# A four-layer graph network on one core: edge lists loaded in 112 and 15 rows, and an attention stage that scales straight from PSUM

## The chip, the cores and the metric

The kernel runs on one core of one Trainium2 chip, in one launch. The metric is device time in microseconds: the median of three runs of the kernel before is 4458.48 us (4456.98 to 4460.39). Engines are named as the profile names them: PE is TensorE (PEld its weight load), DVE is VectorE, ACT is ScalarE, POOL is GpSimd, SP is SyncE. A q behind an engine's name is its queue: what the engine's sequencer does itself, such as issuing a transfer or loading registers.

## The reference, cut to what matters

A graph of 6250 nodes with 256 features each and 106250 edges (`src`, `dst`, sorted by `dst`) passes through four layers. Each layer normalises its input, applies a ReLU, runs one message-passing block and adds its result to the input.

```
x = x + linear(concat(h, h[last dst of each src]))                      # layer 0
x = x + layernorm(gelu(mean over (dst, kind) of h[src] @ W_rel + ...))  # layer 1
z = h @ W (4 heads of 64); e = leaky_relu(es[src] + ed[dst])            # layer 2: attention
ex = exp(e - max over dst); out = sum over dst of ex * z[src] / sum over dst of ex
x = x + relu((prelu(sum over dst of m[src]) + h) @ W_post + b)          # layer 3
```

## The kernel before, in words

The program is a row of stages with a barrier between them. Instructions of one engine run in order; engines wait for each other on semaphores alone, and the order on each engine is written out by hand.

**Edge lists.** `last_edges` (the first stage) and `layer1_tables` need the edge arrays in SBUF, 831 edges to a partition. 106250 edges fill 127 partitions (`FULLP`) and 713 places of the last one. SP loads each array by one transfer of 127 rows (L229, L846) and one of a single row (L230, L848), one array after the other on its one queue. `last_edges` packs `dst` and `src` into one word per edge (`pack`, L324), behind the seventh of 28 rounds of one-hot comparisons, and SP stores the packed list (L240). Behind the loads of `last_edges` SP's queue holds the loads of x; behind those of `layer1_tables` it holds the stores of the relation tables (L854).

**`layer1_tables`** multiplies 49 tiles of 128 rows by the weights of all eight relations. For each tile PE transposes the rows and runs 16 matmuls (L1098) into two PSUM halves; ACT copies a half to `o` (L1158) once the store of that half of the tile before has landed, and PE waits for that copy before it writes the half again. Beside this DVE works on the edge lists (from L948), and PE takes part at fixed tiles (`aside`: from tile 10 on, L1107, with the counts of DVE).

**`attention`** goes through 49 groups of 18 items; an item is 128 edges that end in one tile of 128 nodes. While the engines work on group g they prepare group g + 1.

- POOL gathers 128 rows of the node table for each item (L1277) into one of two halves of `G`, which lies in `Hh`. The gathers of group g + 2 in threes wait for the scaling of group g that frees the place.
- ACT builds a selection matrix `S` for each item in two steps (L1315, L1322).
- DVE scales three gathered items by their exponentials (`scale`, L1397: `G` times `r_ex`, 128 x 780), into `gw`. PE multiplies `S` and `gw` (L1572) into one of four PSUM slots, and DVE adds that slot to the sums of the item's tile (`add`, L1407), four items behind the scaling.
- `S` and `gw` have six slots each (`NW`): a scaling waits for the product three items back.
- The number of the tile that an add goes to is a register. DVE loads 18 of them at the head of each group (`row_numbers`, L1619), and then waits for the exponentials (`ex_in`).
- Between the adds, at fixed items, DVE computes the scores of the next group: `score` at item 8 (L1417 on; it waits until all gathers of the next group have landed), the selection of the group after (`select`, L1380), the local scans (L1430, L1431), the carries (L1442, L1443), and the maxima (L1460 to L1463) at item 13. PE turns the scores (`turn`, into the PSUM tensor `pe_t`), the totals and carries (`pm`) and, at item 14, the exponentials (`px`); ACT computes the exponentials and copies the turned ones from `px` to `r_ex` in SBUF (L1340). `rebase` (L1475), behind item 3, scales the sums by a factor that PE puts into `pm` (`facs`).

Layers 1 and 3 sum over edges with the same pattern in `Turns` (gather L1658, selection L1681 or L1684, product L1699, add L1692), which the change does not touch.

## Time and profile before

| | us |
|---|---|
| median of three runs | 4458.48 |
| the profiled execution: its own time | 4453.83 |
| its span (first to last instruction) | 4451.8 |
| busy in the span: PE, DVE, POOL, ACT | 3268.4, 2919.3, 2784.1, 1239.9 |
| `layer1_tables`: first to last matmul of L1098 | 346.9 to 745.1 |
| `attention`: first gather to last add | 1881 to 3115 |

Times inside the trace count from the start of the span. In the profile's lists of instructions (the timeline) a row reads: start, duration, engine, line, operation, the tensor written and the tensors read, shapes, count, and in brackets the engine's idle time before it with what ended it. The granted clock of TensorE is given as a share of full speed: 1.00 is 2.4 GHz, 0.50 is 1.2 GHz.

### The profile page before, as it was taken

Reading aid. Unit: us, or ns where it says so; the run is one execution under the profiler, and the core shown is the slowest. Engines: PE = TensorE matmul, PEld = TensorE weight load, DVE = VectorE, ACT = ScalarE, POOL = GpSimd, SP = SyncE. Lnnn points to the kernel's source line nnn. Section 1 sums busy time; section 2 is a strip of 40 time slices with the busy share of each in tenths; the row PEclk is TensorE's granted clock in tenths of the full one; section 3 lists DMA queues with packets and bytes.
Section 4 is the critical chain, followed back from the end, with each engine's and each line's share of the span. In section 5 each row is a group of like instructions: output and inputs, shape, how many; then the busy total and the mean of one; then the engine's idle time right before and its main releaser. Section 6 shows DMA issues by size and latency. Waiting matters only on the chain. (4 is left out here: it accounts for less than half of the span.)

```text
span 4451.8 us, 62937 instructions
## 1 busy us (share of the span) xinstructions
PE 3268.4 (73%) x10630; PEld 1871.4 (42%) x10631; DVE 2919.3 (66%) x7863; ACT 1239.9 (28%) x3639; POOL 2784.1 (63%) x2875
## 2 busy tenths in 40 slices
PE   3196997777777777657777777777387878778887
PEld 2072443444444444334444444444264443434443
DVE  9674562766666666667777777777845555555555
ACT  0222332222222222245555555554240000000000
POOL 0430303777777777677777777775017777777776
PEclk9998999878887788766766676677697777776767
DMA  2322434333333333344444444442023333333333
GB/s 74 102 71 98 167 153 145 110 111 111 111 111 111 112 111 111 102 125 126 123 127 121 127 122 127 121 129 80 5 71 109 111 110 111 110 111 110 111 111 99
DMA packets 201860, 490.68 MB, mean 110 GB/s; under 512 B 53418, under 2 KB 93470, under 8 KB 201718
## 3 DMA queue, kind: packets, MB, share of 16 engines
q0 software_dynamic: 133616, 366.39, 29.3%
q1 hardware_dynamic: 68102, 122.91, 7.9%
q14 instruction: 115, 0.94, 0.1%
q8 instruction: 27, 0.44, 0.0%
HBM read 408.30 MB, written 86.13 MB: 111 GB/s over the span
## 5 line engine op out<-in xcount | busy, mean ns | idle before, releaser
L1692 DVE TENSOR_TENSOR b_sums<-b_sums,a_ps 128x256 f32 x1764 | 742.3, 421 | 556.7 <-PE a_ps L1699 534.1
L1277 POOL DMA_INDIRECT Hh<-z_t,at_r_idx x882 | 930.5, 1055 | 270.4 <-issue 250.3
L1658 POOL DMA_INDIRECT a_G<-m_t,a_r_idx x882 | 836.4, 948 | 329.3 <-issue 245.8
L1658 POOL DMA_INDIRECT Hh<-rel_t,a_r_idx x882 | 838.2, 950 | 324.8 <-issue 235.2
L1572 PE MATMUL at_ps<-at_gw,at_S 128*128 128x260 f32 x1764 | 821.8, 589 | 186.2 <-DVE b_sums L1407 140.6
L1699 PE MATMUL a_ps<-a_G,a_S 128*128 128x256 f32 x1764 | 790.9, 557 | 225.4 <-DVE a_S L1684 83.9
L1699 PE MATMUL a_ps<-Hh,a_S 128*128 128x256 f32 x1764 | 703.7, 499 | 296.8 <-issue 124.5
L1699 PEld LDWEIGHTS a_ps<-a_G,a_S 128*128 128x128 f32 x1764 | 374.6, 255 | 612.8 <-DVE a_S L1684 271.4
L1699 PEld LDWEIGHTS a_ps<-Hh,a_S 128*128 128x128 f32 x1764 | 340.5, 231 | 610.6 <-issue 270.8
L1572 PEld LDWEIGHTS at_ps<-at_gw,at_S 128*128 128x128 f32 x1764 | 385.4, 270 | 370.7 <-issue 141.4
L1407 DVE TENSOR_TENSOR b_sums<-b_sums,at_ps 128x260 f32 x882 | 372.8, 423 | 103.6 <-DVE b_sums L1407 50.1
L1681 DVE TENSOR_SCALAR a_S<-iota,a_r_dst,a_r_wgt 128x128 f32<-128x128 f32 x882 | 315.5, 358 | 138.0 <-issue 78.9
L1098 PE MATMUL t_psO<-Hh,t_rowsT 128*128 128x512 f32 x784 | 349.4, 599 | 38.4 <-ACT t_o L1158 38.4
L1322 ACT ACTIVATE at_S<-at_tmp,one_c 128x128 f32<-128x128 f32 x882 | 338.8, 389 | 59.2 <-PE at_ps L1572 56.7
L1315 ACT ACTIVATE at_tmp<-iota,at_r_dst 128x128 f32<-128x128 f32 x882 | 337.5, 388 | 0.0
L1397 DVE TENSOR_TENSOR at_gw<-Hh,at_r_ex 128x780 f32<-128x780 f32 x294 | 283.7, 965 | 78.6 <-PE at_ps L1572 78.0
L1684 DVE TENSOR_SCALAR a_S<-iota,a_r_dst 128x128 f32<-128x128 f32 x882 | 260.6, 296 | 92.3 <-PE a_ps L1699 73.4
L1098 PEld LDWEIGHTS t_psO<-Hh,t_rowsT 128*128 128x128 f32 x784 | 146.8, 192 | 206.0 <-issue 205.6
L2004 ACT COPY a_rowsT<-a_psT 128x256 f32<-128x256 f32 x49 | 18.3, 373 | 583.5 <-PE a_psT L2067 583.5
L1158 ACT COPY t_o<-t_psO 128x1024 f32<-128x1024 f32 x98 | 99.2, 1012 | 262.4 <-PE t_psO L1098 219.4
L1668 ACT COPY a_r_dst<-item_dst 128x18 f32 (+1 forms) x98 | 20.2, 206 | 520.5 <-PE a_ps L1699 508.8
L1527 PE MATMUL at_pd<-at_edp,at_sel 128*128 x882 | 147.0, 192 | 10.9 <-DVE at_oh L1381 10.0
(367 smaller groups left out, 3527.9 us busy)
## 6 DMA issues: line engine op xcount, KB each, us to landing
rel_t<-t_o SPq DMA_DIRECT2D x98, 512.0 KB, 2.6
at_drow<-item_ldst_d SPq DMA_DIRECT2D x49, 576.0 KB
Hh<-rel_t,a_r_idx POOLq DMA_INDIRECT x882, 2.8
Hh<-z_t,at_r_idx POOLq DMA_INDIRECT x882
a_G<-m_t,a_r_idx POOLq DMA_INDIRECT x882, 2.8
z_t<-a_o SPq DMA_DIRECT2D x49, 132.0 KB, 1.9
h_d<-Hh SPq DMA_DIRECT2D x5, 1280.0 KB, 5.4
m_t<-m_o SPq DMA_DIRECT2D x50, 128.0 KB, 1.7
```

What stands on the lines that cost most here:

```text
L1098: last = pe.matmul(psO[s][:, a - s * q * D:a - s * q * D + 512], rowsT[:, t % 2, k, :], w[:, k, a:a + 512], start=(k == 0), stop=(k == 1))
L1277: pool.indirect_dma_start(out=G[:, b, k, :], out_offset=None, in_=env["z_t"][:, :], in_offset=bass.IndirectOffsetOnAxis(ap=r_idx[:, b, k:k ...
L1315: act.activation(tmp[:, slot(k, b), :], env["iota"][:, :], ACT.Abs, bias=r_dst[:, b, k:k + 1], scale=-1.0).then_inc(apart, 1)
L1322: act.activation(S[:, k % NW, :], tmp[:, slot(k, b), :], ACT.Relu, bias=env["one_c"][:, 0:1], scale=-1.0).then_inc(built, 1)
L1397: v.tensor_tensor(gw[:, w:w + Q, :].rearrange("p k (h f) -> p k h f", h=H), G[:, b, k:k + Q, 0:WZ].rearrange("p k (h f) -> p k h f", h=H), ...
L1407: v.tensor_tensor(to, to, ps[slot(k, b)][:, 0:WZ], ALU.add).then_inc(added, 1)
L1572: pe.matmul(ps[slot(k, b)][:, 0:WZ], S[:, k % NW, :], gw[:, k % NW, :], start=True, stop=True)\
L1658: pool.indirect_dma_start(out=self.G[:, k, :], out_offset=None, in_=self.table[:, :], in_offset=bass.IndirectOffsetOnAxis(ap=self.r_idx[:, ...
L1681: v.tensor_scalar(self.S[:, k % NS, :], self.env["iota"][:, :], self.r_dst[:, c:c + 1], self.r_wgt[:, c:c + 1], ALU.is_equal, ALU.mult).th ...
L1684: v.tensor_scalar(self.S[:, k % NS, :], self.env["iota"][:, :], self.r_dst[:, c:c + 1], None, ALU.is_equal).then_inc(self.built, 1)
L1692: v.tensor_tensor(to, to, self.ps[k % NS][:, :], ALU.add).then_inc(self.added, 1)
L1699: pe.matmul(self.ps[k % NS][:, :], self.S[:, k % NS, :], self.G[:, k, :], start=True, stop=True)\
```

## The change

Edge arrays are loaded, and the packed list is stored, in two transfers of 112 and 15 rows in place of one of 127 (`EVEN`); the semaphores count the added transfers.

In the attention stage the scaling reads the exponentials from the PSUM tensor that PE turned them into (`px`, now one for each parity of the group); the copy of ACT and `r_ex` go. To free a PSUM bank the turned scores move from `pe_t` into `pm`, and for that PE waits before `turn` until `rebase` has read `facs` (`factors_out`); before it turns exponentials PE waits until the scalings of the group before last have read that `px`. `S` and `gw` get nine slots; `gw` moves into `Hh`, behind `G`. The tile numbers are loaded in six loads of three, each issued behind a scaling.

```
@@ -21,6 +21,7 @@
 CG = -(-CH // P)
 FULLP = E // CH
 REST = E - FULLP * CH
+EVEN = ((0, FULLP // 16 * 16), (FULLP // 16 * 16, FULLP))
 U = 18
 ITEMS = U * RT
 assert ITEMS >= CH + RT - 1
...
@@ -226,7 +227,8 @@
                 sp.wait_ge(fill, 3)
                 whole = FULLP * CH
                 for t, name in ((di, "dst"), (si, "src")):
-                    sp.dma_start(t[0:FULLP, :], A[name][0:whole].rearrange("(p f) -> p f", f=CH)).then_inc(el, 16)
+                    for a, b in EVEN:
+                        sp.dma_start(t[a:b, :], A[name][a * CH:b * CH].rearrange("(p f) -> p f", f=CH)).then_inc(el, 16)
                     sp.dma_start(t[FULLP:FULLP + 1, 0:REST], A[name][whole:E].rearrange("(a f) -> a f", a=1))\
                         .then_inc(el, 16)
                 for c in range(0, RT - 1, 12):
...
@@ -237,7 +239,8 @@
                 sp.dma_start(pack[E:EP].rearrange("(a f) -> a f", a=1), X[P - 1:P, RT, 0:EP - E].bitcast(I32))\
                     .then_inc(kept, 16)
                 sp.wait_ge(packed, 1)
-                sp.dma_start(pack[0:whole].rearrange("(p f) -> p f", f=CH), di[0:FULLP, :]).then_inc(kept, 16)
+                for a, b in EVEN:
+                    sp.dma_start(pack[a * CH:b * CH].rearrange("(p f) -> p f", f=CH), di[a:b, :]).then_inc(kept, 16)
                 sp.dma_start(pack[whole:E].rearrange("(a f) -> a f", a=1), di[FULLP:FULLP + 1, 0:REST])\
                     .then_inc(kept, 16)
                 for c in range(0, NT, 10):
...
@@ -320,7 +323,7 @@
 
                 def pack():
 
-                    v.wait_ge(el, 64)
+                    v.wait_ge(el, 96)
                     chain(v.tensor_scalar(di, di, 13, None, ALU.logical_shift_left))
                     v.tensor_tensor(di, di, si, ALU.bitwise_or).then_inc(packed, 1)
 
...
@@ -843,8 +846,9 @@
                 sp.wait_ge(padded, 3)
                 whole = FULLP * CH
                 for t, name in (("ends", "dst"), ("starts", "src"), ("kinds", "edge_type_8")):
-                    sp.dma_start(b[t][0:FULLP, :], A[name][0:whole].rearrange("(p f) -> p f", f=CH))\
-                        .then_inc(ends_in, 16)
+                    for lo, hi in EVEN:
+                        sp.dma_start(b[t][lo:hi, :], A[name][lo * CH:hi * CH].rearrange("(p f) -> p f", f=CH))\
+                            .then_inc(ends_in, 16)
                     sp.dma_start(b[t][FULLP:FULLP + 1, 0:REST], A[name][whole:E].rearrange("(a f) -> a f", a=1))\
                         .then_inc(ends_in, 16)
                 load_rows(sp, lb, [(bias[:, :], A["L1_gnn_bias"])])
...
@@ -942,7 +946,7 @@
             @block.vector
             def _(v):
                 chain = Chain(v, dv)
-                v.wait_ge(ends_in, 96)
+                v.wait_ge(ends_in, 144)
                 v.wait_ge(cst, 5)
                 df = b["dst"]
                 chain(v.tensor_copy(df, b["ends"]))
...
@@ -1182,7 +1186,8 @@

 K_SCORE, K_SELECT, K_LOCAL, K_CARRY, K_MAX, K_EXP = 8, 9, 10, 12, 13, 14
 Q = 3
-NW = 2 * Q
+NW = 3 * Q
+assert (LAG - 1) // Q == LAG // Q
 
 
 def slot(k, b):
...
@@ -1239,13 +1244,16 @@
         cd = ph.sb("cd", [HS, 2])
         fd, fe, one = ph.sb("fd", [1, H]), ph.sb("fe", [1, H]), ph.sb("one", [1, P])
         noh, fac = ph.sb("noh", [P, 1]), ph.sb("fac", [P, H])
-        r_ex = ph.sb("r_ex", [P, 2, H, U])
         tmp = ph.sb("tmp", [P, NA, P])
-        S, gw = ph.sb("S", [P, NW, P]), ph.sb("gw", [P, NW, WZ])
+        S = ph.sb("S", [P, NW, P])
+        gw = env["Hh"][:, :, :].rearrange("p t d -> p (t d)")[:, 2 * U * WR:2 * U * WR + NW * WZ].rearrange(
+            "p (k w) -> p k w", w=WZ)
         ps = [ph.ps(f"ps{i}", [P, 512]) for i in range(NA)]
-        pd, pe_t, px, pm = (ph.ps(n, [P, 512]) for n in ("pd", "pe_t", "px", "pm"))
+        pd, pm = (ph.ps(n, [P, 512]) for n in ("pd", "pm"))
+        px = [ph.ps(f"px{i}", [P, 512]) for i in range(2)]
         ed = pd[:, 0:U * W].rearrange("p (k q h) -> p k h q", q=3, h=H)
         tots = pm[0:1, 0:4 * HS].rearrange("p (q h s) -> p q h s", q=4, h=H)
+        turned_e = pm[0:HS, 4 * HS + 16:4 * HS + 16 + P]
         back, facs = pm[0:HS, 4 * HS:4 * HS + 2], pm[:, 4 * HS + 4:4 * HS + 4 + H]
         const, past, go, staged, cols, link, selected, looked, scored, turned, ev_in = (ph.sem(n) for n in (
             "const", "past", "go", "staged", "columns", "link", "selected", "looked_up", "scored", "scores_turned",
...
@@ -1253,8 +1261,8 @@
         local, tots_out, tots_in, carried, packed, carries_in, carries_out, differ, factor, factors_in = (
             ph.sem(n) for n in ("local_scans", "totals_out", "totals_in", "carries", "packed", "carries_in",
                                 "carries_out", "difference", "factor", "factors_in"))
-        shifted, exps, turned_back, ex_in, apart, built, scaled, products, added = (ph.sem(n) for n in (
-            "shifted", "exps", "exps_turned", "exps_in", "distances", "selections", "scaled", "products", "added"))
+        shifted, exps, turned_back, factors_out, apart, built, scaled, products, added = (ph.sem(n) for n in (
+            "shifted", "exps", "exps_turned", "factors_out", "distances", "selections", "scaled", "products", "added"))
         split, parts = ph.sem("split"), ph.sem("ed_parts")
         gs = [ph.sem(f"gathered{i}") for i in range(2)]
         rl = [ph.sem(f"rows_loaded{i}") for i in range(2)]
...
@@ -1324,7 +1332,7 @@
 
                 def scores_in(g):
                     act.wait_ge(turned, g + 1)
-                    act.copy(ev[:, :], pe_t[0:HS, 0:P]).then_inc(ev_in, 1)
+                    act.copy(ev[:, :], turned_e).then_inc(ev_in, 1)
 
                 def totals_in(g):
                     act.wait_ge(tots_out, g + 1)
...
@@ -1336,8 +1344,6 @@
                     act.activation(fe[:, :], fd[:, :], ACT.Exp).then_inc(factor, 1)
                     act.wait_ge(shifted, g + 1)
                     act.activation(ex[:, :], ex[:, :], ACT.Exp).then_inc(exps, 1)
-                    act.wait_ge(turned_back, g + 1)
-                    act.copy(flat(r_ex[:, b, :, :]), px[:, 0:HS]).then_inc(ex_in, 1)
 
                 def step(g, b, n):
                     i = U * g
...
@@ -1396,7 +1402,7 @@
                     w = k % NW
                     v.tensor_tensor(gw[:, w:w + Q, :].rearrange("p k (h f) -> p k h f", h=H),
                                     G[:, b, k:k + Q, 0:WZ].rearrange("p k (h f) -> p k h f", h=H),
-                                    r_ex[:, b, :, k:k + Q].rearrange("p h k -> p k h").unsqueeze(3)
+                                    px[b][:, 0:HS].rearrange("p (h k) -> p k h", h=H)[:, k:k + Q, :].unsqueeze(3)
                                     .to_broadcast([P, Q, H, F + 1]), ALU.mult).then_inc(scaled, 1)
 
                 def add(i, k, b, tile):
...
@@ -1470,23 +1476,25 @@
                     c(v.tensor_scalar(noh[:, :], oh[:, b:b + 1], -1.0, 1.0, ALU.mult, ALU.add))
                     v.wait_ge(factors_in, g + 1)
                     c(v.tensor_scalar(fac[:, :], facs, oh[:, b:b + 1], noh[:, 0:1], ALU.mult, ALU.add))
+                    v.sem_inc(factors_out, 1)
                     wait(v, added, U * g)
                     to = tile_of(sums, tile).rearrange("p (h f) -> p h f", h=H)
                     c(v.tensor_tensor(to, to, fac[:, :].unsqueeze(2).to_broadcast([P, H, F + 1]), ALU.mult))
                     assert c.n == CN - C_REBASE
 
                 def step(g, b, n):
-                    t = row_numbers(nc, mybir.EngineType.DVE, env["item_tile"][0:1, bass.ds(TS * g, U)], NT - 1)
-                    v.wait_ge(ex_in, g + 1)
+                    v.wait_ge(turned_back, g + 1)
                     for k in range(U):
                         if k % Q == 0:
                             scale(U * g + k, k, b)
+                            t = row_numbers(nc, mybir.EngineType.DVE,
+                                            env["item_tile"][0:1, bass.ds(TS * g + k, Q)], NT - 1)
                         if k >= LAG:
-                            add(U * g + k - LAG, k - LAG, b, t[k])
+                            add(U * g + k - LAG, k - LAG, b, t[k % Q])
                         elif not (isinstance(g, int) and g == 0):
-                            add(U * g + k - LAG, U + k - LAG, 1 - b, t[k])
+                            add(U * g + k - LAG, U + k - LAG, 1 - b, t[k % Q])
                         if k == LAG - 1:
-                            rebase(g, b, t[LAG])
+                            rebase(g, b, t[LAG % Q])
                         if k == K_SCORE and more(g, 1):
                             score(g + 1, 1 - b, n + b)
                         if k == K_SELECT and more(g, 2):
...
@@ -1532,8 +1540,9 @@
 
                 def turn(g):
                     pe.wait_ge(scored, g + 1)
+                    wait(pe, factors_out, g)
                     pe.sem_inc(past, 1)
-                    pe.transpose(pe_t[0:HS, 0:P], flat(e[:, :, :]), ident[:, :]).then_inc(turned, 1)
+                    pe.transpose(turned_e, flat(e[:, :, :]), ident[:, :]).then_inc(turned, 1)
 
                 def totals(g, b):
 
...
@@ -1551,13 +1560,15 @@
                                             ident[0:1, 0:1])
                     last.then_inc(carries_in, 1)
 
-                def exponentials(g):
+                def exponentials(g, b):
                     pe.wait_ge(factor, g + 1)
                     pe.wait_ge(carries_out, g + 1)
                     pe.matmul(facs, one[:, :], fe[:, :], start=True, stop=True).then_inc(factors_in, 1)
                     pe.wait_ge(exps, g + 1)
                     pe.sem_inc(past, 1)
-                    pe.transpose(px[:, 0:HS], ex[:, :], ident[0:HS, 0:HS]).then_inc(turned_back, 1)
+                    wait(pe, scaled, U // Q * (g - 1))
+                    pe.sem_inc(past, 1)
+                    pe.transpose(px[b][:, 0:HS], ex[:, :], ident[0:HS, 0:HS]).then_inc(turned_back, 1)
 
                 def step(g, b, n):
                     if more(g, 1):
...
@@ -1583,14 +1594,14 @@
                             if k == K_CARRY:
                                 carries(g + 1)
                             if k == K_EXP:
-                                exponentials(g + 1)
+                                exponentials(g + 1, 1 - b)
                 pe.wait_ge(parts, 1)
                 look(0, range(U // 2), look_tiles(0, 0))
                 look(0, range(U // 2, U), look_tiles(0, 1))
                 turn(0)
                 totals(0, 0)
                 carries(0)
-                exponentials(0)
+                exponentials(0, 0)
                 look(1, range(U // 2), look_tiles(1, 0))
                 groups(pe, step)
```

## Rows read from the trace of the kernel before

**Rows 1.** Timeline of SP's queue and DVE in the first stage.

```profile
10.75 15.53 SPq L230 DMA_DIRECT2D Hh<-in_src  x1
...
41.33 0.59 DVE L324 TENSOR_SCALAR Hh<-Hh 128x831 int32<-128x831 int32 x1 [2.95 <-DMA Hh<-in_src]
```

**Rows 2.** Timeline of SP's queue at the head of layer 1's tables.

```profile
347.39 0.26 SPq L846 DMA_DIRECT2D b_sums<-in_dst  x1
...
371.16 16.48 SPq L848 DMA_DIRECT2D b_sums<-in_edge_type  x1
...
388.10 31.96 SPq L854 DMA_DIRECT2D rel_t<-t_o  x8
```

**Rows 3.** Timeline of ACT there.

```profile
401.16 1.01 ACT L1158 COPY t_o<-t_psO 128x1024 f32<-128x1024 f32 x1 [42.75 <-DMA rel_t<-t_o]
```

**Rows 4.** Timeline of PE there: tiles 1 and 2.

```profile
356.64 7.03 PE L1098 MATMUL t_psO<-Hh,t_rowsT 128*128 128x512 f32 x16
...
402.32 9.25 PE L1098 MATMUL t_psO<-Hh,t_rowsT 128*128 128x512 f32 x16 [38.42 <-ACT t_o L1158]
```

**Rows 5.** Timeline of DVE there: its first instruction and its wait for PE.

```profile
399.60 0.59 DVE L948 CAST b_sums<-b_sums 128x831 f32<-128x831 int32 x1 [55.58 <-DMA b_sums<-in_edge_type]
...
468.47 0.21 DVE L961 COPY t_bnd<-t_pb 128x50 f32<-128x50 f32 x1 [13.65 <-PE t_pb L1107]
```

**Rows 6.** Busy time by stretch: us, PE, PEld, DVE, ACT, POOL, granted clock, DMA, GB/s.

```profile
364.00:402.00 38.00, 0.00 (x0) 0.00 (x0) 2.30 (x4) 0.84 (x1) 0.00 (x0) 0.57 0.15 54
```

**Rows 7.** The page's costliest groups: busy us, mean ns, idle before.

```profile
L1692 DVE TENSOR_TENSOR b_sums<-b_sums,a_ps 128x256 f32 x1764 | 742.3, 421 | 556.7 <-PE a_ps L1699 534.1
L1277 POOL DMA_INDIRECT Hh<-z_t,at_r_idx x882 | 930.5, 1055 | 270.4 <-issue 250.3
L1658 POOL DMA_INDIRECT a_G<-m_t,a_r_idx x882 | 836.4, 948 | 329.3 <-issue 245.8
```

**Rows 8.** Timeline of POOL in one group of the attention stage.

```profile
2368.59 0.95 POOL L1277 DMA_INDIRECT Hh<-z_t,at_r_idx  x1 [0.30 <-issue]
...
2372.35 1.35 POOL L1277 DMA_INDIRECT Hh<-z_t,at_r_idx  x1 [0.30 <-issue]
2374.00 1.12 POOL L1277 DMA_INDIRECT Hh<-z_t,at_r_idx  x1 [0.30 <-issue]
2375.43 1.74 POOL L1277 DMA_INDIRECT Hh<-z_t,at_r_idx  x1 [0.30 <-issue]
...
2385.17 1.64 POOL L1277 DMA_INDIRECT Hh<-z_t,at_r_idx  x1 [0.30 <-issue]
```

**Rows 9.** Timeline of DVE in the same group.

```profile
2370.22 0.38 DVE L1417 TENSOR_REDUCE at_y<-at_pd 128x72 f32<-128x216 f32 x1 [1.50 <-DMA Hh<-z_t,at_r_idx]
...
2372.77 0.81 DVE L1380 TENSOR_SCALAR at_sel<-at_drow,at_pidx 128x2304 bf16<-128x2304 bf16 x1
...
2373.95 0.41 DVE L1430 TENSOR_TENSOR_SCAN at_fw<-at_lk,at_ev 72x128 f32<-72x128 f32 x1
...
2375.38 0.97 DVE L1397 TENSOR_TENSOR at_gw<-Hh,at_r_ex 128x780 f32<-128x780 f32 x1
...
2376.59 0.30 DVE L1442 TENSOR_TENSOR_SCAN at_out_f<-at_add_f,at_in_f 1x76 f32<-1x76 f32 x1
...
2379.11 0.48 DVE L1461 TENSOR_TENSOR_SCAN at_bw<-at_lk,at_cd,at_ev 72x128 f32<-72x128 f32 x1
...
2385.02 0.97 DVE L1397 TENSOR_TENSOR at_gw<-Hh,at_r_ex 128x780 f32<-128x780 f32 x1 [1.87 <-PE at_ps L1572]
```

**Rows 10.** Groups of instructions in the attention stage: busy us, mean ns, idle before.

```profile
L1407 DVE TENSOR_TENSOR b_sums<-b_sums,at_ps 128x260 f32 x851 | 359.7, 423 | 99.6 <-DVE b_sums L1407 47.8 <-PE at_ps L1572 24.9 <-DVE at_in_f L1434 13.4
...
L1475 DVE TENSOR_TENSOR b_sums<-b_sums,at_fac 128x260 f32 x48 | 20.6, 429 | 7.0
```

**Rows 11.** Loads of registers, all stages: ns min/median/max.

```profile
L1619 DVEq TENSOR_LOAD <-item_tile x150: 351/1794/2083, 762.5 to 4435.0; - x150
...
L1619 ACTq TENSOR_LOAD <-turn_tile x50: 305/309/517, 751.2 to 1858.9; - x50
```

More of the change, by code:

```diff
@@ L239, in _ @@
                 sp.wait_ge(packed, 1)
-                sp.dma_start(pack[0:whole].rearrange("(p f) -> p f", f=CH), di[0:FULLP, :]).then_inc(kept, 16)
+                for a, b in EVEN:
+                    sp.dma_start(pack[a * CH:b * CH].rearrange("(p f) -> p f", f=CH), di[a:b, :]).then_inc(kept, 16)
                 sp.dma_start(pack[whole:E].rearrange("(a f) -> a f", a=1), di[FULLP:FULLP + 1, 0:REST])\
@@ L265, in _ @@
                 pool.wait_ge(ready, 1)
-                pool.wait_ge(kept, 48)
+                pool.wait_ge(kept, 64)
                 for n, (a, b) in enumerate(batches):
@@ L369, in _ @@
                 sc.act(act)
-                act.wait_ge(kept, 48)
+                act.wait_ge(kept, 64)
                 for t in range(NT):
@@ L1184 @@
 Q = 3
-NW = 2 * Q
+NW = 3 * Q
+assert (LAG - 1) // Q == LAG // Q
 def slot(k, b):
@@ L1255, in attention @@
                                 "carries_out", "difference", "factor", "factors_in"))
-        shifted, exps, turned_back, ex_in, apart, built, scaled, products, added = (ph.sem(n) for n in (
-            "shifted", "exps", "exps_turned", "exps_in", "distances", "selections", "scaled", "products", "added"))
+        shifted, exps, turned_back, factors_out, apart, built, scaled, products, added = (ph.sem(n) for n in (
+            "shifted", "exps", "exps_turned", "factors_out", "distances", "selections", "scaled", "products", "added"))
         split, parts = ph.sem("split"), ph.sem("ed_parts")
@@ L1326, in scores_in @@
                     act.wait_ge(turned, g + 1)
-                    act.copy(ev[:, :], pe_t[0:HS, 0:P]).then_inc(ev_in, 1)
+                    act.copy(ev[:, :], turned_e).then_inc(ev_in, 1)
                 def totals_in(g):
@@ L1478, in step @@
                 def step(g, b, n):
-                    t = row_numbers(nc, mybir.EngineType.DVE, env["item_tile"][0:1, bass.ds(TS * g, U)], NT - 1)
-                    v.wait_ge(ex_in, g + 1)
+                    v.wait_ge(turned_back, g + 1)
                     for k in range(U):
@@ L1483, in step @@
                             scale(U * g + k, k, b)
+                            t = row_numbers(nc, mybir.EngineType.DVE,
+                                            env["item_tile"][0:1, bass.ds(TS * g + k, Q)], NT - 1)
                         if k >= LAG:
-                            add(U * g + k - LAG, k - LAG, b, t[k])
+                            add(U * g + k - LAG, k - LAG, b, t[k % Q])
                         elif not (isinstance(g, int) and g == 0):
-                            add(U * g + k - LAG, U + k - LAG, 1 - b, t[k])
+                            add(U * g + k - LAG, U + k - LAG, 1 - b, t[k % Q])
                         if k == LAG - 1:
-                            rebase(g, b, t[LAG])
+                            rebase(g, b, t[LAG % Q])
                         if k == K_SCORE and more(g, 1):
@@ L1534, in turn @@
                     pe.wait_ge(scored, g + 1)
+                    wait(pe, factors_out, g)
                     pe.sem_inc(past, 1)
-                    pe.transpose(pe_t[0:HS, 0:P], flat(e[:, :, :]), ident[:, :]).then_inc(turned, 1)
+                    pe.transpose(turned_e, flat(e[:, :, :]), ident[:, :]).then_inc(turned, 1)
                 def totals(g, b):
@@ L1552, in carries, with exponentials @@
                     last.then_inc(carries_in, 1)
-                def exponentials(g):
+                def exponentials(g, b):
                     pe.wait_ge(factor, g + 1)
@@ L1559, in exponentials @@
                     pe.sem_inc(past, 1)
-                    pe.transpose(px[:, 0:HS], ex[:, :], ident[0:HS, 0:HS]).then_inc(turned_back, 1)
+                    wait(pe, scaled, U // Q * (g - 1))
+                    pe.sem_inc(past, 1)
+                    pe.transpose(px[b][:, 0:HS], ex[:, :], ident[0:HS, 0:HS]).then_inc(turned_back, 1)
                 def step(g, b, n):
@@ L1585, in step @@
                             if k == K_EXP:
-                                exponentials(g + 1)
+                                exponentials(g + 1, 1 - b)
                 pe.wait_ge(parts, 1)
@@ L1592, in _ @@
                 carries(0)
-                exponentials(0)
+                exponentials(0, 0)
                 look(1, range(U // 2), look_tiles(1, 0))
```

27 lines of the change are left out of this document (16 added, 11 removed).

## The prediction

> **What bounds the kernel now.** I read the profile in this order: the slices of the page for the stages, then in each stage that the change touches the timeline of the engine that the others wait for. Three places matter.
>
> In the first stage SP issues the load of `src` at 10.75 us and its queue is held for 15.53 us [rows 1]; DVE, which bounds the stage with back-to-back comparisons, reaches `pack` and sits idle 2.95 us for the edge data [rows 1].
>
> In `layer1_tables` the first edge load is issued at 347.39 us, the last row of the third is still being issued until 387.6, and the first store of a table, which lies behind them on SP's queue, goes out at 388.10 [rows 2]. ACT therefore waits 42.75 us to reuse its staging half [rows 3], and PE stands still 38.42 us at its third tile [rows 4]. The tile before took 7.03 us, the tile behind the pause 9.25 [rows 4]: over the pause the granted clock averages 0.57 [rows 6], that is mostly the lower level. DVE starts on the edge lists at 399.60 and still waits 13.65 us for PE afterwards, at tile 10 [rows 5]. So PE, not DVE, carries the rest of this stage.
>
> In `attention` no engine but POOL is always occupied. Its 882 gathers are busy 930.5 us and idle 270.4 before them [rows 7]: 1200.9 / 882 = 1.362 us each, 24.5 us for 18, and the idle time is a constant 0.30 us of issue [rows 8]. DVE waits each group for the last gather of the next one, 1.50 us [rows 9]. Why a gather is as long as it is decides the stage. In layers 1 and 3 the same instruction has a mean of 948 ns [rows 7]; here it has 1055 [rows 7]. The excess, 107 ns x 882 = 94 us, or 1.9 us per group, sits in few gathers: the fourth takes 1.35, the fifth 1.12, the sixth 1.74, the thirteenth 1.64, all others about 0.95 [rows 8]. Laid beside DVE, the sixth begins at 2375.43, just after a scaling that began at 2375.38 and ends at 2376.35; the gather ends at 2377.17, that is 0.82 us behind it. The thirteenth begins at 2385.17, inside the scaling of 2385.02 to 2385.99, and ends at 2386.81, again 0.82 behind [rows 8, 9]. A gather that begins while DVE scales waits until the scaling is over. The scaling reads two tensors in SBUF. The adds of layers 1 and 3 read one tensor in SBUF and one in PSUM; 1764 of them, 742 us, lie beside gathers whose mean stays at 948 [rows 7]. So an add does not hold a gather up.
>
> **The change part by part.** All sums are against the profiled execution's own 4453.83 us (span 4451.8 and 2.0 around it), which lies 4.65 below the median of 4458.48.
>
> *Edge loads, first stage.* 127 rows are one transfer whose row follows row: 15.53 us for 127 is 0.122 us a row. 112 and 15 rows split into seven and one rows for each of 16 or 15 lanes, about 1 us, if they split. If the 15 rows stay in one lane, 15 x 0.122 = 1.8 us. Either way the data are there long before `pack`; 2.95 us go. What SP queues behind them (the loads of x, the store of the packed list) moves forward. The gathers that need the packed list start only when DVE has finished all comparisons, so they move by the 2.95 and no more. **-2.95.** If nothing splits, 0.
>
> *Edge loads, `layer1_tables`.* Nine issues of about 0.26 us [rows 2] end near 350; three arrays at 1 to 3 us have landed by 353 to 358. The first table store then waits for ACT's copy alone, and PE goes on: the third tile begins 7.03 us and a step of 0.06 after the second, at 363.7 instead of 402.32: 38.6; and it runs at the full clock, 9.25 - 7.03 = 2.2. **-40.8.** Is the gain kept? DVE's start moves by 41 to 46 us (399.60 to 353 to 358), at least as much as PE, so its 13.65 us of waiting at tile 10 remain; from there on DVE and PE hand each other work at fixed tiles and all of it moves together. Bounds: 30, if landings beside the stores hold a few tiles; 43.
>
> *Exponentials in PSUM.* The scaling keeps its 780 elements. Its price with a PSUM operand is not in the trace; nearest are 260 elements, 423 ns with PSUM (L1407) and 429 without (L1475) [rows 10]. So I keep 0.965 us; bounds 0.93 and, if a PSUM operand repeated over 65 features were read at half speed, 1.8. The Trainium skill ("VectorE: DVE Perf Modes", "Rules for kernel authors") advises a copy to SBUF first where many operations read a PSUM result, which speaks against this edit, since six scalings read it; it gives no price, the rows just named show none for an add, and a price would be the third rival below.
>
> What the edit brings is that a scaling now has one SBUF operand, like an add. I place the group's gathers anew, 1.25 us apart from 2368.59, with DVE behind its wait of 2370.22 as it was [rows 8, 9]. The fourth begins at 2372.34, and the selection of 2372.77 to 2373.58 held its end (2373.70): its 0.40 stays. The fifth begins inside the first local scan (2373.95): 0.17 stays. The sixth loses 0.79. The seventh now begins at 2376.7, inside the one-row scan of 2376.59: about 0.15. The ninth begins at 2379.3, inside the scan of 2379.11: about 0.2. The thirteenth loses 0.69. With 0.1 for the rest the excess is 1.0 instead of 1.9 to 2.0: -0.95 a group, x 49 = -47. Bounds: nothing gained; -75, if the moved gathers also miss the scans. The rule of the Trainium skill ("SBUF — State Buffer", "Who interferes with whom") is that a DVE instruction with two SBUF inputs holds up a GpSimd instruction that reads SBUF, and one with a single SBUF input does not; this trace agrees (0.82 us behind two scalings, 948 ns beside PSUM adds), and by it the sum would be the same -47, against 0 in the first rival.
>
> *ACT's copy gone, nine slots, six loads.* These are off the path as long as POOL bounds the stage. DVE without its 1.50 us wait needs 24.5 - 1.5 = 23.0 us a group, the new pace of POOL is 24.5 - 0.95 = 23.5. The load of 18 tile numbers costs DVE most of the 1.87 us idle at the head of a group [rows 9]; I take 1.4. A load of three lies near the loads of four (ACT's, 0.31; DVE's shortest, 0.351; longest 0.52 [rows 11]) and is issued while a scaling of 0.965 runs, so it is hidden; if it had to wait for the scaling's end, 6 x 0.45 = 2.7 would be exposed. DVE then needs 21.6, or 24.3 in that case. Its wait for the last gather is what is late next, about 1.9 us. The added waits: PE's before `turn` is for `rebase` at item 3, while `turn` already waits for scores of item 8 on the same engine; PE's before turning exponentials is for scalings of a group ago. Both are met before they are reached; behind each stand the products, which would otherwise stop. Nine slots let a scaling run ahead of the product three back: PE is waited for little here (24.9 us over 851 adds [rows 10]). Behind the last gather there is no POOL to wait for: the last group saves the load and the hop over ACT, 1.4 and about 1 us, and the first group the hop, 0.3. **-47 - 3 = -50.**
>
> Sum: 4453.83 - 2.95 - 40.8 - 50 = 4360.1; against the median, 4458.48 - 93.75 = **4364.7, I say 4364**.
>
> **The rivals.**
> 1. *The scaling holds POOL whatever it reads*, say because it is long. For: both long gathers hit a scaling, and the trace has no long DVE instruction with PSUM. Against: selections of 0.81 us hold only a gather's end, scans of 0.41 hold its beginning, so length is not what decides. Attention then gives 3 us: 4458.5 - 43.75 - 3 = 4412. Chance 0.11.
> 2. *DVE becomes the bound*, the loads being exposed: 24.3 a group against 24.5, -10 and -3: 4402. Against: the loads' times go with the count of registers (0.31 for four, 1.79 for 18 or 19 [rows 11]) and not with what runs beside them. Chance 0.07.
> 3. *Slower than before*: the repeated PSUM operand is read at half speed, 1.8 us a scaling. DVE then needs 21.6 + 6 x 0.83 = 26.6 us a group, POOL waits for it, +2.1 x 49 = +103 against -43.75: 4518. It outweighs the edge loads from 1.6 us a scaling on (21.6 + 6 x 0.63 = 25.4, which is 24.5 + 43.75 / 49); below that it only eats the gain. Nothing in the rows speaks for it but the rule above. Chance 0.03.
> 4. *The split does not split*: -50 alone, 4408. Against: stores of 128 rows and 512 KB leave at 31.96 / 8 = 4.0 us each [rows 2], so many lanes exist. Chance 0.03.
> 5. *All collisions miss*: attention -78, 4337. Chance 0.04.
>
> **How the numbers follow.** The forecast has 0.72, with its own range of 4345 to 4390 (30 to 70 us from attention). The range for 8 in 10 reaches to 4340 and up to 4403, which takes in part of the second rival and leaves out the first, third and fourth and most of the fifth. Faster by over 0.2% (9 us; about what a measurement of this kernel tells from no change): the forecast and rivals 1, 2, 4 and 5, 0.94 with something for a mishap I do not see; the same 0.02; slower 0.04.
>
> **What would show it.** In the first stage no idle time of DVE before L324. In `layer1_tables` L948 starts before 360, no idle of ACT on a store, and all tiles from the second on take 7.0 us, at a granted clock of 1.00. In attention the gathers' mean is 990 to 1010 ns, no gather ends 0.82 us behind a scaling, long ones sit at the fourth and fifth place, POOL's idle stays at 0.30, L1397 stays below 1 us, and DVE's wait at L1417 is 1.5 to 2.5 us. A mean of 1055 is the first rival; gaps on POOL with DVE never waiting at L1417 the second or third. The forecast is wrong if `layer1_tables` keeps a pause on PE, or if POOL's pace in attention stays above 24.2 us a group.

## The result, and the profile after

The changed kernel takes 4342.03 us (median of four runs, 4340.41 to 4342.85); the kernel before, run beside it on the same chip, 4459.43 (4456.98 to 4461.07). The ratio is 0.9737, with a 95% interval of 0.9720 to 0.9754. The forecast was 4364, 22 us too long; the range of 4340 to 4403 holds the time, close to its lower end. The profiled execution takes 4341.35 us (span 4339.6), 112.5 less than that of before.

Laid side by side, the two traces put the difference in three places. The first stage's gathers start 3.1 us earlier; the layer 1 tables hand over another 40.6 us; attention, from its first gather to its last add, falls from 1233.4 to 1160.7 us, 72.7 less. What is left, some 4 us the other way, is spread over stages that run the same code and whose starts differ by 2 to 3 us from one execution to another.

First stage: DVE in the changed kernel. The columns of a timeline are start, duration, engine, line, operation and tiles; the brackets hold the idle time before and what ended it.

```profile
38.26 0.58 DVE L327 TENSOR_SCALAR Hh<-Hh 128x831 int32<-128x831 int32 x1
```

L327 is the L324 of before; its row has no bracket: the 2.95 us of waiting [rows 1] are gone.

Layer 1 tables, SP's queue, PE and DVE:

```profile
346.96 0.79 SPq L850 DMA_DIRECT2D b_sums<-in_edge_type  x2
...
351.36 42.84 SPq L858 DMA_DIRECT2D rel_t<-t_o  x13
```

```profile
360.86 7.03 PE L1102 MATMUL t_psO<-Hh,t_rowsT 128*128 128x512 f32 x16
```

```profile
352.07 0.59 DVE L952 CAST b_sums<-b_sums 128x831 f32<-128x831 int32 x1 [10.75 <-DMA b_sums<-in_edge_type]
```

```profile
424.79 0.21 DVE L965 COPY t_bnd<-t_pb 128x50 f32<-128x50 f32 x1 [17.50 <-PE t_pb L1111]
```

Two transfers of one array issue in 0.79 us where the last row alone took 16.48 to issue [rows 2]; the first store of a table leaves at 351.36 instead of 388.10; the third tile, shown here, runs from 360.86 and the pause of 38.42 us ahead of it [rows 4] is gone. DVE still waits for PE at the bounds, now 17.50 us instead of 13.65 [rows 5], so PE carries the stage and the gain stays. The granted clock there (the last three columns are clock, DMA share and GB/s):

```profile
361.00:400.00 39.00, 39.00 (x100) 17.64 (x99) 37.72 (x75) 15.68 (x24) 2.14 (x4) 1.00 0.48 177
```

It is 1.00 with PE always busy, against 0.57 over the pause [rows 6].

Attention: the page's groups (busy us, mean ns, idle before), then one group on POOL and on DVE.

```profile
L1285 POOL DMA_INDIRECT Hh<-z_t,at_r_idx x882 | 858.4, 973 | 270.3 <-issue 229.2
...
L1403 DVE TENSOR_TENSOR Hh<-Hh,at_px 128x780 f32<-128x780 f32 x294 | 281.9, 959 | 3.7 <-issue 3.4
```

```profile
2398.94 1.11 POOL L1285 DMA_INDIRECT Hh<-z_t,at_r_idx  x1 [0.30 <-issue]
2400.35 0.94 POOL L1285 DMA_INDIRECT Hh<-z_t,at_r_idx  x1 [0.30 <-issue]
```

```profile
2398.88 0.41 DVE L1436 TENSOR_TENSOR_SCAN at_fw<-at_lk,at_ev 72x128 f32<-72x128 f32 x1
...
2400.30 0.96 DVE L1403 TENSOR_TENSOR Hh<-Hh,at_px 128x780 f32<-128x780 f32 x1
```

The gathers' mean is 973 ns instead of 1055 [rows 7]. The gather of 2400.35 begins inside the scaling of 2400.30, which ends at 2401.26, and takes 0.94 us; in the kernel before, such a gather took 1.64 to 1.74 [rows 8, 9]. The gather of 2398.94 begins inside the first local scan, which reads two tensors of SBUF, and is still held, 1.11 us. The scaling with its PSUM operand takes 959 ns, 965 with both operands in SBUF.

Two other holds are left, in about every second group:

```profile
2328.25 1.33 POOL L1285 DMA_INDIRECT Hh<-z_t,at_r_idx  x1 [0.30 <-issue]
...
2343.85 1.20 POOL L1285 DMA_INDIRECT Hh<-z_t,at_r_idx  x1 [0.30 <-issue]
```

```profile
2328.65 0.81 DVE L1386 TENSOR_SCALAR at_sel<-at_drow,at_pidx 128x2304 bf16<-128x2304 bf16 x1
...
2343.80 0.43 DVE L1482 TENSOR_TENSOR b_sums<-b_sums,at_fac 128x260 f32 x1 [0.26 <-DVE at_fac L1478]
```

The first gather began ahead of the selection (L1386) and ends 0.12 us behind it; the second began inside the multiplication of `rebase` (L1482), whose operands both lie in SBUF, and ends 0.82 behind it.

What ended the waits ahead of the scores, L1417 before (us in total, times, the longest) and L1423 now (us in total, times):

```profile
DVE at_y L1417 <- DMA Hh<-z_t,at_r_idx: 84.4, 47, 7.1
```

```profile
  PE at_pd L1535: 40.3, 45
```

That last row is the one I had not looked for. A look is PE's small matmul into `pd` for one item, which fetches `ed[dst]` for the item's edges; the scores need all 18. Before, DVE waited there for the last gather of the next group; now, but for 4 waits of 17.9 us in all, it waits for PE's last look, 0.89 us a group. The scores start 3.8 to 4.3 us behind the end of that gather, where they started 1.9 to 2.0 behind it, and 0.07 us behind the look. A different loop sets the pace. TensorE's clock hardly differs: from 1990 to 2900 us the granted clock is 0.68 before and 0.69 now.

### The profile page after: what moved, and what is told of

The parts are those of the page before. It is cut to its first block and busy times, and to the rows that moved or that the text cites. A ratio compares the mean times of both kernels' runs of the same rounds, so it can differ in the third digit from the quotient of the medians.

```text
span 4339.6 us, 63449 instructions
## 1 busy us (share of the span) xinstructions
PE 3191.9 (74%) x10630; PEld 1859.9 (43%) x10631; DVE 2932.3 (68%) x7863; ACT 1220.1 (28%) x3590; POOL 2716.1 (63%) x2875
## 5 line engine op out<-in xcount | busy, mean ns | idle before, releaser
L1285 POOL DMA_INDIRECT Hh<-z_t,at_r_idx x882 | 858.4, 973 | 270.3 <-issue 229.2
L1710 PE MATMUL a_ps<-a_G,a_S 128*128 128x256 f32 x1764 | 743.3, 538 | 270.4 <-DVE a_S L1695 127.0
L1583 PE MATMUL at_ps<-Hh,at_S 128*128 128x260 f32 x1764 | 793.7, 571 | 168.7 <-DVE b_sums L1413 117.3
L1583 PEld LDWEIGHTS at_ps<-Hh,at_S 128*128 128x128 f32 x1764 | 372.0, 261 | 342.2 <-issue 143.3
L1403 DVE TENSOR_TENSOR Hh<-Hh,at_px 128x780 f32<-128x780 f32 x294 | 281.9, 959 | 3.7 <-issue 3.4
L1535 PEld LDWEIGHTS at_pd<-at_edp,at_sel 128*128 128x128 bf16 x882 | 112.1, 127 | 96.4 <-issue 50.7
```

The source lines that it names most:

```text
L1285: pool.indirect_dma_start(out=G[:, b, k, :], out_offset=None, in_=env["z_t"][:, :], in_offset=bass.IndirectOffsetOnAxis(ap=r_idx[:, b, k:k ...
L1403: v.tensor_tensor(gw[:, w:w + Q, :].rearrange("p k (h f) -> p k h f", h=H), G[:, b, k:k + Q, 0:WZ].rearrange("p k (h f) -> p k h f", h=H), ...
L1583: pe.matmul(ps[slot(k, b)][:, 0:WZ], S[:, k % NW, :], gw[:, k % NW, :], start=True, stop=True)\
L1710: pe.matmul(self.ps[k % NS][:, :], self.S[:, k % NS, :], self.G[:, k, :], start=True, stop=True)\
```

## The experiments

A gather is "held" when a DVE instruction makes it longer; "the port" below stands for the access to SBUF over which POOL and DVE hold each other. The "excess of a group" is what its 18 gathers take beyond 0.945 us each, the length of one that nothing holds, from the traces. "Pace" is the mean distance of the first scalings of groups 8 to 41, counted from 0. Attention runs from its first gather to its last add. POOL's own floor is 18 x (0.945 + 0.303) = 22.5 us a group. All times below are medians of four runs, the ratios against the kernel before on the same chip, intervals +-0.0017 at most. The runs come from several chips, on which the kernel before took 4454.99 to 4459.57 us, so a difference between two times can be off by 2 to 4 us against that of their ratios.

| kernel | us | ratio | attention | pace | excess | the scores wait last for |
|---|---|---|---|---|---|---|
| before | 4459.43 | 1 | 1233.4 | 24.55 | 1.98 | gather |
| edges | 4410.41 | 0.9899 | 1235.1 | 24.57 | 2.01 | gather |
| slots_only | 4413.15 | 0.9902 | 1234.1 | 24.57 | 1.99 | gather |
| psum_only | 4391.65 | 0.9856 | 1213.6 | 24.23 | 0.42 | PE |
| psum_slots | 4394.38 | 0.9859 | 1214.4 | 24.23 | 0.41 | PE |
| loads_only | 4377.89 | 0.9822 | 1196.5 | 23.73 | 1.25 | gather |
| slots_and_loads | 4375.55 | 0.9820 | 1196.5 | 23.70 | 1.24 | gather |
| psum_loads | 4358.18 | 0.9778 | 1176.8 | 23.39 | 0.27 | PE |
| changed kernel | 4342.03 | 0.9737 | 1160.7 | 23.04 | 0.51 | PE |
| look_early | 4324.87 | 0.9706 | 1148.3 | 22.74 | 0.25 | gather |

All but the first have the split edge transfers, and `gw` behind `G` in `Hh`. Gathers that begin inside a scaling are counted below by the DVE instruction that started last before them, without those that begin in a scaling's last 0.15 us, which are hardly held.

**Edges alone** (attention as before, but for the place of `gw`):

```
-sp.dma_start(t[0:FULLP, :], ...)
+for a, b in EVEN:                       # (0, 112), (112, 127)
+    sp.dma_start(t[a:b, :], ...)
```

> The kernel before with its edge transfers in 112 and 15 rows, and nothing of attention's edits. The two traces put 3.1 us of the gain in the first stage, 40.6 in the layer 1 tables and 73 in attention; if these are independent, this kernel comes out at 4459.4 - 44 = 4415 us, with attention as long as before (gathers' mean 1055 ns). If part of attention's gain came from the earlier or faster clocked stages ahead of it, it comes out below 4405 and the gathers' mean falls. If the pause of PE in the tables were paid back later, as in a stage that DVE bounds, above 4425.

4410.41 us. The trace has attention at 1235.1 and the gathers' mean at 1057 ns:

```profile
L1285 POOL DMA_INDIRECT Hh<-z_t,at_r_idx x882 | 932.0, 1057 | 270.4 <-issue 250.9
```

So the edges give 45.7 us by themselves, forecast 43.75, and nothing of it is paid back or passed on to attention. Moving `gw` is worth nothing there either.

**Exponentials in PSUM alone**, with the edges:

```
-v.tensor_tensor(gw, G, r_ex, mult)      # r_ex: ACT's copy in SBUF
+v.tensor_tensor(gw, G, px[b], mult)     # px: the transpose's bank; NW = 2 * Q, one load of 18
```

> The split of the edge transfers and the exponentials in PSUM; six slots and one load of 18 tile numbers a group, as before. Theory A (the gain of attention is the port: a scaling with one SBUF operand no longer holds GpSimd's gathers): most of attention's 73 us, 4345 to 4365 us, gathers that begin while a scaling runs at no excess (0.47 us each before), gathers' mean 980 to 1000 ns, DVE idle at the head of a group for the load of 18 (about 1.5 us) with the end of a group later by that. Theory B (the gain is DVE's loop: slots and loads): 4395 to 4415 us.

4391.65 us: only 18.8 below the edges alone. Theory A had 45 to 65 us, so as a statement on the time it falls. As a statement on the port it holds: 174 gathers begin inside a scaling, with an excess of 0.003 us each; with the edges alone it was 159 with 0.49 each, 78 us of attention's 98. So the port is shown, and the size it was given is not. The rest of the gain is turned into a new wait:

```profile
L1285 POOL DMA_INDIRECT Hh<-z_t,at_r_idx x882 | 854.3, 969 | 321.6 <-issue 241.4
...
L1403 DVE TENSOR_TENSOR Hh<-Hh,at_px 128x780 f32<-128x780 f32 x294 | 282.3, 961 | 78.6 <-PE at_ps L1582 77.9
```

```profile
2335.18 0.94 POOL L1285 DMA_INDIRECT Hh<-z_t,at_r_idx  x1 [1.03 <-DVE Hh L1403]
```

```profile
2333.38 0.97 DVE L1403 TENSOR_TENSOR Hh<-Hh,at_px 128x780 f32<-128x780 f32 x1 [1.88 <-PE at_ps L1582]
```

```profile
  PE at_pd L1534: 45.5, 47
```

POOL's idle time rises from 270.4 to 321.6 us: twice a group it stands idle for 0.8 to 1 us on average (0.30 of it its own issue) until a scaling has freed places for the next gathers. DVE no longer waits for gathers but, in 47 groups, for PE's look (the last row). Its idle time ahead of the first scaling of a group is 1.88 us in the group shown; in it DVE loads 18 tile numbers, 1.58 us, and nothing covers that. The profile puts this wait down to a product of PE, which was done earlier. DVE and PE now set the pace, 24.2 us.

**Slots and loads without PSUM:**

```
-NW = 2 * Q
+NW = 3 * Q
-t = row_numbers(nc, DVE, item_tile[TS * g : + U])         # ahead of the first scaling
+t = row_numbers(nc, DVE, item_tile[TS * g + k : + Q])     # behind each scaling
```

> The split of the edge transfers, nine slots and six loads of three; the exponentials stay in SBUF, copied by ACT. Theory A: a scaling still reads two tensors of SBUF and still holds the gathers that begin in it, so attention gains 10 us at most: 4403 to 4417 us, gathers' mean 1040 to 1060 ns. Theory B: most of attention's 73 us is here: 4345 to 4370. A third reading (the scalings now sit elsewhere against the gathers, and hit more or fewer of them) would move the excess per gather to other places of the group and the time by up to 30 us to either side.

4375.55 us, between the two theories' numbers, as the third reading has it: the scalings still hold gathers, but 197 at 0.21 us each (42 us). Taken apart:

> The split edge transfers and six loads of three; exponentials in SBUF, six slots. GpSimd sets the pace here, so the time follows its held gathers: 22.5 us a group and the excess. If the loads are what moved the scalings to better places against the gathers in the run with slots and loads (excess 1.24 us a group, 23.7 us), this one is like it: 4370 to 4382 us. If the slots did that, it stays like the split alone: 4405 to 4415, excess 2.0.

> The split edge transfers and nine slots; exponentials in SBUF, one load of 18. By the first reading of the run before (the loads move the scalings) 4405 to 4415 us and an excess of 2.0 us a group; by the second (the slots do) 4370 to 4385.

```profile
L1285 POOL DMA_INDIRECT Hh<-z_t,at_r_idx x882 | 894.9, 1015 | 270.5 <-issue 255.3
...
L1405 DVE TENSOR_TENSOR Hh<-Hh,at_r_ex 128x780 f32<-128x780 f32 x294 | 283.6, 965 | 6.5 <-ACT at_r_ex L1348 3.4
```

(the page of loads_only). Slots alone do nothing: 4413.15. Loads alone do it all: 4377.89, 32.5 us below the edges. POOL sets the pace in both, so the load as such is hidden; it is the place of the scalings that counts. With the load at the head gone (L1405 idle 78.7 us with the edges alone, 6.5 here), 174 gathers begin inside a scaling and meet 0.34 us of its rest on average, instead of 0.53; their excess falls from 78.2 to 38.6 us, 39.6, and attention by 38.6.

**PSUM with loads, and with slots:**

> The changed kernel with six slots in place of nine. In the run with the exponentials in PSUM alone DVE's scores follow PE's last look by 0.06 us and GpSimd waits up to 1.6 us for scalings: DVE's loop sets the pace, 24.2 us a group, of which the load of 18 tile numbers at its head is some 1.5. If the six loads remove that and the slots do nothing, this kernel is as fast as the changed one: 4338 to 4348 us, 23.0 us a group. If the slots are what shortens DVE's loop (a scaling need not wait for the product three back), it stays near 4391 minus a few us, 4365 to 4390, with DVE waiting for PE's products ahead of the scalings.

> The changed kernel with one load of 18 tile numbers a group in place of six of three. If the load is what DVE's loop pays, 4385 to 4396 us, as with the exponentials in PSUM alone, and the pace 24.0 to 24.2 us a group with GpSimd waiting for scalings. If the slots pay, 4342 to 4360.

Slots do nothing while the load of 18 is there: 4394.38. The six loads bring the pace of DVE and PE from 24.23 to 23.39; the nine slots bring the rest, to 23.04, which I had expected to be nothing: 4358.18 against 4342.03, between the two forecasts. With six slots DVE waits 6.1 us ahead of scalings for PE's products (L1403, the stage's sum), with nine not at all; by the mean starts within a group, 0.20 of the 0.35 us is lost at the second scaling and the add behind it. PSUM is worth 18.8 alone and 19.7 beside the loads; the loads 32.5 alone and 33.5 beside PSUM; the slots nothing, but 16 beside both (18 by the ratios). That PSUM and the loads add up looks like chance: the loads work in two ways, alone by moving the scalings (excess 2.01 to 1.25 us, POOL sets the pace), beside PSUM by shortening the loop of DVE and PE (24.23 to 23.39). Only the slots need both others to have moved the bound.

**The early look.** PE's last look of a group stands behind the product of item 8, and that waits for the PSUM bank that DVE's own add just before the scores frees. DVE therefore waits for a trip over PE that it started itself.

```
-if more(g, 1) and k < U // 2:
-    look(g + 1, (U // 2 + k,), t)
+if more(g, 1) and k < U // 2 - 1:
+    look(g + 1, (U // 2 + k,) if k < U // 2 - 2 else (U - 2, U - 1), t)
```

> The changed kernel with PE's last look of a group one item earlier (items 16 and 17 both at item 7), so that DVE's scores at item 8 do not wait for PE's last matmul of the distances (0.88 us a group in the changed kernel). If DVE and PE set attention's pace of 23.0 us a group, up to 0.88 x 49 = 43 us less than 4342, and at least to POOL's floor of 18 x 1.25 = 22.5 plus collisions: 4310 to 4325 us. If POOL sets it (22.5 and 0.5 of gathers held by scans and rebase), no gain: 4337 to 4345, and the wait only moves to another row.

4324.87 us (4324.08 to 4325.57), 17 below the changed kernel (14 by the ratios) and the fastest of all; the ratios' intervals, 0.9690 to 0.9722 and 0.9720 to 0.9754, just touch, and the traces bear it out: attention 1148.3 against 1160.7. What ended the waits ahead of the scores:

```profile
  DMA Hh<-z_t,at_r_idx: 45.3, 48
```

The scores wait for the gathers again, in 48 of 49 groups, and start 1.9 to 2.0 us behind the last one; POOL sets the pace, 22.5 and an excess of 0.25. The group became 0.30 us shorter, not 0.88: POOL was that close behind.

**A memset on DVE**, to see who sets the pace of the changed kernel. At item 16:

> The changed kernel with one memset of 256 elements a row (some 0.3 us, written nowhere else) on DVE at item 16 of each group; it costs a measurement its price, no output depends on it. If DVE and PE set the pace of the changed kernel (DVE's scores follow PE's last look by 0.07 us, and 4 us behind the last gather), every group is longer by the memset: 49 x 0.3 = 15 us, 4353 to 4360. If GpSimd sets the pace and its agreement with DVE's is no accident, the wait of 0.88 us ahead of the scores takes the memset in: 4338 to 4346.

> The same memset in the kernel with the early look, where the scores begin 1.9 to 2.0 us behind the last gather, that is when it has landed, and 0.2 to 0.4 us behind PE's last look: GpSimd sets the pace, and 0.3 us on DVE are mostly hidden: 4322 to 4331 us. If DVE's loop sets it here too, 4324.9 + 15 = 4340.

The first told nothing of the question: the memset takes 0.272 us and the pace went from 23.04 to 23.05, because it fell into the 0.21 us in which an add waits for the add before it. In the second, too, attention stays at 1148.2 us. By the ratios both kernels are 7 to 9 us longer than without the memset (4349.20 us, 0.9753, and 4336.74, 0.9725): the first time lies between its two forecasts, the second above its own. In the traces attention is within 1 us, and the stages behind it, which the memset does not touch, take 1342.4 us in both, against 1338.7 and 1337.9 without it. The traces are of the fastest of four executions each (4343.05 and 4330.59 us), so the rest does not show in them, and why it is so is open. Behind the scores:

```
 score(g + 1, 1 - b, n + b)
+v.memset(pad[:, :, :], 0.0)     # 128 x 512
```

> The memset again, of 512 elements a row (some 0.54 us by the 0.272 that 256 took), now on DVE behind the scores of item 8, where the next scaling follows without a gap; at item 16 it fell into the 0.21 us in which an add waits for the add before it, and the pace in the trace stayed at 23.05 us. If the loop of DVE and PE sets the pace of the changed kernel, each group is longer by nearly the whole memset: 0.45 to 0.54 us x 49 = 22 to 26 us, 4364 to 4368, and GpSimd's slack behind the scalings shrinks. If GpSimd sets it, DVE's waits ahead of the scores and adds take it in, and the time stays within 5 us of 4342.

4354.97 us; attention 1176.4, 15.7 more; pace 23.35. The memset's 0.485 us lengthen the group by 0.31, and the shortest mean distance from the end of a scaling to the gather that takes its place falls from 3.87 to 0.97 us (0.81 is what it is when the gather waits for the scaling). DVE and PE do set the pace of the changed kernel, though 0.17 us of the memset is taken in on the way, so the range of 4364 to 4368 was too high.

**Four numbers in a load**, of which three are used:

> The changed kernel with four tile numbers in each of the six loads, of which three are used. The load of three took 0.74 to 0.76 us on DVE, not 0.31 as forecast; the loads of four of ACT took 0.31. If loads go in fours and what is left over singly, this load takes 0.31 to 0.36 us. The scaling ahead of it, 0.96 us, covers either, so the time stays at 4338 to 4346 us. If a load is longer for every register it has, it takes over 0.8 us and the time is the same or longer.

```
-item_tile[TS * g + k : + Q]
+item_tile[TS * g + k : + Q + 1]
```

4369.04 us, 27 slower than the changed kernel. The first reading falls; the second fits the time but not the shortest loads. DVE's loads between 1900 and 2900 us, changed kernel first (ns min/median/max):

```profile
L1630 DVEq TENSOR_LOAD <-item_tile x261: 740/747/772, 1899.3 to 2898.0; - x131
```

```profile
L1630 DVEq TENSOR_LOAD <-item_tile x254: 348/962/981, 1901.5 to 2895.7; - x127
```

The loads of four fall apart, 84 at 0.35 and 170 at 0.96 us, by their place in the group: those at items 0 and 12 take 0.35 us, those at 3, 6, 9 and 15 take 0.96. A group's numbers start at a multiple of 20, so the short ones are those whose first number stands at a multiple of four. A load of three takes 0.747, three times 0.25; 0.96 is four times 0.24. A load of 0.96 no longer fits beside the scaling of 0.96: the add behind it comes 0.1 to 0.2 us later, four times a group, and the pace is 23.6.

## Why the prediction was right, and where it was not

*Edges: right.* -43.75 forecast; 45.7 measured alone, 3.1 and 40.6 in the two stages by the traces. Each sign came: no idle time ahead of `pack`, L952 at 352.07, tiles of 7.03 us at a clock of 1.00, DVE still waiting for PE at tile 10. Rival 4 is out.

*The port: right, shown.* A scaling with one SBUF operand holds no gather (0.003 us each over 174). Rival 1 is out; so is rival 3, the scaling takes 959 ns. The rule of the Trainium skill ("SBUF — State Buffer", "Who interferes with whom") agrees with both halves of this: no excess beside scalings that read one SBUF tensor, and 0.17 us still beside the local scans, which read two. The page states the rule for a single SBUF input only outside DVE's 2-port modes, and says that an instruction in such a mode contends with GpSimd too; the prediction's wording lacks this condition. The selection reads one tensor of SBUF and does hold gathers here, some 0.37 us in the changed kernel; no run shows which mode it is in. The Trainium skill's choice between accepting the rate of a PSUM source and copying it to SBUF before many operations ("VectorE: DVE Perf Modes", "Rules for kernel authors") had no price here that a copy could save: 959 ns against 965.

*Attention's size: wrong,* -50 against -72.7. Three steps of the working failed.

1. "I place the group's gathers anew ... with DVE behind its wait of 2370.22 as it was". DVE did not stay there. Its wait for the gather went away, and it settled about 2.3 us later against the gathers. The holds that I had carried over moved or vanished: an excess of 0.51, not 1.0, at the sixth, seventh and eighteenth gather and not at the fourth and fifth. The selection still holds a gather, the sixth, for some 0.37 us, but in 22 of 49 groups, about every second one; `rebase` holds the eighteenth for 0.25 in 19 groups; the local scan holds the seventh for 0.17 in nearly all.
2. "DVE without its 1.50 us wait needs 24.5 - 1.5 = 23.0 us a group". The wait for the landing covered another: in the kernel before, PE's last look ends only 0.7 us ahead of the scores. So with the rest of DVE's loop as it was the trace allowed no less than 24.55 - 0.7 = 23.85, and with PSUM alone it was 24.2. The 21.6 that the prediction gave DVE with the loads moved became 23.04 (23.39 with six slots), so that DVE and PE, not POOL, were last.
3. "These are off the path as long as POOL bounds the stage." Loads alone gave 38.6 us of attention while POOL bounded it, by moving the scalings to where gathers meet less of them. And with PSUM alone POOL no longer bounds, so the loads were what the PSUM edit needed: it alone gives 21.5 us of attention, not 47. The load of three, put near 0.31 us, takes 0.747; the scaling's 0.959 still hides it, by 0.2.

So the time fell inside the range in part by luck: the forecast gave nearly the whole of attention's term to one edit out of three, which gives less than half of it alone (21.5 us of 47), and two edits that it put at little made up for that and more. Of its signs the gathers' mean (973 ns, not 990 to 1010), the places of the long ones and DVE's wait ahead of the scores (0.89 us for PE, not 1.5 to 2.5 for the gathers) did not come. The time lies nearer to rival 5 (attention -78, 4337) than to the forecast, but not for rival 5's reason: gathers are still held, 0.51 us a group, and POOL isn't what bounds.

Rival 2 was half right, on the engine and not on the time: a loop of DVE and PE is what bounds the changed kernel, at 23.04 us, not 24.3, and not because of the loads. That POOL's pace, 22.5 + 0.51, comes out at that of DVE with POOL never idle for more than its 0.31 is, I take it, the port itself: POOL runs ahead until it meets holds that keep it back. The trace fits this: from group 13 on POOL's groups take 23.34 and 22.73 us in turn, the long ones being those with the holds by the selection and `rebase`. It was not tested by itself.

## What to carry to other kernels

Where two engines lock each other's port, the cost depends on their phase: an edit that only shifts one engine by a microsecond a group can be worth as much as one that removes the lock. The sum of single effects is no safe forecast: here 18.8, 32.5 and nothing make 51 us, and the three edits together gave 68. Before taking a wait away, find what comes second at that instruction (how long ago the other things that it waits for were done), since this, and not the busy time, bounds what can be gained. And try edits in combination: here one edit was worth nothing alone and 16 us beside the other two.

## What the runs showed of the hardware that I had not expected

A register load on DVE went by alignment: four numbers that start at a multiple of four took 0.35 us, four that don't 0.96, three 0.75; the loads of 18 took 1.6 us in attention. By these numbers, padding each trio to an aligned four would make the loads shorter by half; it was not tried.

A gather can be held in two places, and which one depends on when it begins. In all kernels, one that begins in the first local scan, but for its last part, ends 0.75 to 0.76 us behind the scan, and one that begins in a selection, some 0.1 us or more behind its start, ends 0.81 to 0.83 behind it, as behind the scalings with two SBUF operands. One that began up to half a us ahead of the selection is held at its end instead: it ends 0.12 us behind the selection (0.115 to 0.127 in all kernels). The scalings show no such second hold: with the edges alone, all but one of the 167 gathers that began 0.1 to 0.7 us ahead of one took 0.945 us, within 0.03.

DVE is held as well. The copy L1454 takes 0.40 us on average in the changed kernel, where nearly all of them end 0.01 to 0.02 us behind a gather that began about 0.56 ahead of them, and 0.18 with the early look, where the gathers begin at other times. The selection takes 0.82 us in the changed kernel and 0.94 with the early look, where it ends 0.58 behind a gather that began some 0.6 ahead of it.
